# Layer hand-overs in a four-layer kernel: projections moved, first expert fetches moved, four weight buffers in layer 1, group norm by Ln and Exp

### Which function is being tuned?

```python
x = L0_attn_x
xn = _layernorm(x, axis=-1)
s = _L0_attn_ref(xn, ...)            # selective scan, then y @ W_out + b_out
g = _silu(_L0_ffn_ref(xn, ...))      # two of eight 3-matrix GELU experts per token
x = x + s * g
xn = _layernorm(x, axis=-1)
s = _L1_attn_ref(xn, ...)            # 16-head softmax attention; z @ Wout; xn + z
g = _silu(_L1_ffn_ref(xn, ...))      # two of eight SwiGLU experts per token
x = x + s * g
...                                  # layer 2: norm attention and 16 experts
xn = _layernorm(x, axis=-1)
s = _L3_attn_ref(xn, ...)
g = _silu(_L3_ffn_ref(xn, ...))      # attention, then one of eight ReLU experts
x = x + s * g

# end of _L3_attn_ref
g = jax.nn.silu(xg @ Wg)
y = _wkv6(r, k, v, w, time_faaaa)
mu = y.mean(-1, keepdims=True)
var = y.var(-1, keepdims=True)
yn = ((y - mu) / jnp.sqrt(var + LN_EPS)).reshape(b, t, c) * ln_w + ln_b
return yn * g @ Wo
```

### What does the change do?

Layer 0: the projection `scan_out` goes ahead of `combine`, and SyncE fetches the results in the projection's stage. Layer 1: the projection `o1` goes behind the experts, and the results are fetched in it; the first weights and rows of the experts are fetched by SyncE inside the attention, ahead of its last store; the weight ring is four deep, and the row ring lies in other memory. Layer 3: results are fetched in the group norm; the group norm takes exp(-0.5 ln(var + eps)) on ScalarE in place of a square root on ScalarE and a reciprocal on VectorE; the SiLU of g goes to the near part of `wkv`. All three expert stages end without the wait for landed results. At the start the row codes are issued ahead of the fill of the row table, the wait for codes goes to the scatter, and the selectors are cast in the stage `scan_in`.

```diff
@@ scan_inputs
         def _(pool):
+            pool.wait_ge(arrivals.coded, 16)
             pool.wait_ge(arrivals.filled, 16)
...
         def _(dve):
+            dve.wait_ge(arrivals.sel, 16)
+            nc.vector.tensor_copy(kit.sel[:, :, :].rearrange("p a b -> p (a b)"), flat_slots(kit, SEL_SLOT, 3)[0:96, 0:40 * P]).then_inc(cast, 1)
+            dve.wait_ge(cast, 1)
@@ experts_and_scan, and alike in both sorted expert stages
-            for r in range(2):
-                sp.wait_ge(arrivals.returned[r], 32 * ((n_blocks - 1 - r) // 2 + 1))
@@ combine (and alike in finish)
-        @block.sync
-        def _(sp):
-            for c in range(NC):
-                for k in range(top):
-                    from_rows = results_dram[k * TOK + c * CH:k * TOK + (c + 1) * CH].rearrange("(j p) n -> p j n", p=P)
-                    sp.dma_start(rows[:, k, c * per:(c + 1) * per, :], from_rows).then_inc(loaded[c], 16)
@@ attention
-            for p in range(n_pairs - STACKS - 1, n_pairs):
+            for p in range(n_pairs - STACKS - 1, n_pairs - 1):
                 store(p)
+            if scatter is not None:
+                scatter.start(sp)
+            store(n_pairs - 1)
@@ wkv, stage near
+        @block.scalar
+        def _(act):
+            for c in range(NC):
+                nc.scalar.activation(kit.chunk(g, c), kit.chunk(g, c), ACT.Silu)
@@ group_norm
+        @block.sync
+        def _(sp):
+            start(sp)
...
+            nc.scalar.preload_act_table_set("natural_log_exp_and_others")
...
-                nc.scalar.activation(kit.chunk(stat, c), kit.bank(4 + c), ACT.Sqrt, bias=kit.c("eps_wkv")).then_inc(std_ready, 1)
-            for c in range(NC):
-                nc.scalar.activation(kit.chunk(g, c), kit.chunk(g, c), ACT.Silu).then_inc(silu_done, 1)
+                nc.scalar.activation(kit.chunk(stat, c), kit.bank(4 + c), ACT.Ln, bias=kit.c("eps_wkv")).then_inc(logged, 1)
+                act.wait_ge(logged, c + 1)
+                nc.scalar.activation(kit.chunk(stat, c), kit.chunk(stat, c), ACT.Exp, scale=-0.5).then_inc(rstd_ready, 1)
...
-                then(nc.vector.reciprocal(kit.chunk(stat, c), kit.chunk(stat, c)))
@@ Sorted
+E1_RING = 4
...
-        for b in range(E3_RING):
+        for b in range(self.ring):
             self.fetch_weights(sp, b)
         sp.wait_ge(self.scattered, 16 * NT * self.top)
         for b in range(E3_AHEAD):
             self.fetch_rows(sp, b)
@@ new
+def load_results(sp, returned, n_blocks, results_dram, top, rows, loaded):
+    per = NT // NC
+    for r in range(2):
+        sp.wait_ge(returned[r], 32 * ((n_blocks - 1 - r) // 2 + 1))
+    for c in range(NC):
+        for k in range(top):
+            from_rows = results_dram[k * TOK + c * CH:k * TOK + (c + 1) * CH].rearrange("(j p) n -> p j n", p=P)
+            sp.dma_start(rows[:, k, c * per:(c + 1) * per, :], from_rows).then_inc(loaded[c], 16)
@@ start_rows
-            act.dma_start(by_lines(slots_dram).bitcast(U32), by_lines(fill_dram)).then_inc(arrivals.filled, 16)
             act.dma_start(tokens.rearrange("p k j n -> p (k j) n")[:, :, P:P + 1].bitcast(U32),
                           codes_dram.unsqueeze(2), allow_slow_non_contiguous=True).then_inc(arrivals.coded, 16)
+            act.dma_start(by_lines(slots_dram).bitcast(U32), by_lines(fill_dram)).then_inc(arrivals.filled, 16)
@@ layer0
-    await_rows(kit, arrivals)
     sort_tokens(kit, "r0", ...)
-    cast_selectors(kit, arrivals, SEL_SLOT)
     scan_inputs(...)
     experts_and_scan(...)
-    combine(kit, "c0", results_dram, TOP0, 0.5, ACT.Silu, rows_at=4, dst=2)
-    project(kit, "scan_out", [(3, "W_out", 12, "b_out", None)])
+    project(kit, "scan_out", [(3, "W_out", 12, "b_out", None)], start=load)
+    combine(kit, "c0", arrivals.results0, TOP0, 0.5, ACT.Silu, rows_at=4, dst=2)
@@ layer1
     attention(kit, "a1", ...)
-    project(kit, "o1", [(3, "o1", RES, None, XN)], start=way.start)
     experts_swiglu_sorted(kit, "e1", way, BLOCKS0, work_at=6, blocks_at=7)
-    combine(kit, "c1", results_dram, TOP0, 1.0, ACT.Silu, rows_at=8, dst=4, weights=weights)
+    project(kit, "o1", [(3, "o1", RES, None, XN)], start=load)
+    combine(kit, "c1", arrivals.results1, TOP0, 1.0, ACT.Silu, rows_at=8, dst=4, weights=weights)
@@ layer3
-    group_norm(kit, "gn", 9, 3, 4, 6)
+    group_norm(kit, "gn", 9, 3, 4, 6, start=load)
     project(kit, "o3", [(RES, "Wo", 9, None, None)])
-    finish(kit, "fin", results_dram, rows_at=5, ...)
+    finish(kit, "fin", arrivals.results3, rows_at=5, ...)
```

More of the change, by code:

```diff
@@ L143, in __init__ @@
         self.returned1, self.rows1 = sems("rows_returned1_", 2), sems("rows_loaded1_", E3_ROWS)
-        self.experts = [[], sems("experts1_loaded", E3_RING), sems("experts2_loaded", 1),
+        self.experts = [[], sems("experts1_loaded", E1_RING), sems("experts2_loaded", 1),
                         sems("experts3_loaded", E3_RING)]
         self.filled3, self.coded3, self.scattered3 = (sems(n, 1)[0] for n in ("slots_filled3_", "rows_coded3_", "rows_scattered3_"))
+        self.results0, self.results1, self.results3 = (sems(n, NC) for n in ("results0_loaded", "results1_loaded", "results3_loaded"))
         self.returned3, self.rows3 = sems("rows_returned3_", 2), sems("rows_loaded3_", E3_ROWS)
@@ L175, in _ @@
             sp.wait_ge(arrivals.small, 16)
[L178 to L186, removed]
 def start_experts(kit, name, sources, cols, landed):
@@ L308, in scan_inputs @@
         neg_abs, exped, logged, own, a_exp = map(st.sem, ("neg_abs", "exped", "logged", "own", "a_exp"))
-        high_ready, rest_ready, middle_ready = map(st.sem, ("high", "rest", "middle"))
+        high_ready, rest_ready, middle_ready, cast = map(st.sem, ("high", "rest", "middle", "cast"))
         block = st.block()
@@ L965, in _, with combine @@
                     give_back(i - 2)
-def combine(kit, name, results_dram, top, scale, func, rows_at, dst, weights=None):
+def combine(kit, name, loaded, top, scale, func, rows_at, dst, weights=None):
     nc = kit.nc
-    rows = flat_slots(kit, rows_at, top).rearrange("p (k j n) -> p k j n", k=top, n=P)
+    rows = result_rows(kit, rows_at, top)
     per = NT // NC
     with Stage(kit, name) as st:
-        loaded = [st.sem(f"loaded{c}") for c in range(NC)]
         summed, weighted = st.sem("summed"), st.sem("weighted")
@@ L1608, in wkv_inputs, with wkv @@
                                   (g, "Wg", g, None, None)], start=way.start)
-def wkv(kit, name, r, kk, v_in, v, w, y, rd, t0, t1, head_decay, tail_decay, key_even, key_odd, v_tok):
+def wkv(kit, name, r, kk, v_in, g, v, w, y, rd, t0, t1, head_decay, tail_decay, key_even, key_odd, v_tok):
     nc = kit.nc
@@ L1778, in _ @@
                     way.fetch_weights(sp, b)
-            for r in range(2):
-                sp.wait_ge(way.returned[r], 32 * ((n_blocks - 1 - r) // 2 + 1))
         @block.tensor
@@ L1933, in _, with group_norm @@
                 way.give_back(b, rows_out[b % 2])
-def group_norm(kit, name, y, square, stat, g):
+def group_norm(kit, name, y, square, stat, g, start):
     nc = kit.nc
     with Stage(kit, name) as st:
-        mean_ready, centered, squared, var_ready, std_ready, own = map(st.sem, ("mean", "centered", "squared", "var", "std", "own"))
-        silu_done = st.sem("silu")
+        mean_ready, centered, squared, var_ready, rstd_ready, own = map(st.sem, ("mean", "centered", "squared", "var", "rstd", "own"))
+        logged = st.sem("logged")
         block = st.block()
+        @block.sync
+        def _(sp):
+            start(sp)
         @block.tensor
@@ L1975, in _ @@
             for c in range(NC):
-                dve.wait_ge(std_ready, c + 1)
-                then(nc.vector.reciprocal(kit.chunk(stat, c), kit.chunk(stat, c)))
+                dve.wait_ge(rstd_ready, c + 1)
                 then(nc.vector.scalar_tensor_tensor(kit.chunk(y, c), kit.chunk(y, c), kit.w("ln_w"), kit.chunk(stat, c), ALU.mult, ALU.mult))
-                dve.wait_ge(silu_done, c + 1)
                 nc.vector.scalar_tensor_tensor(kit.chunk(y, c), kit.chunk(y, c), kit.w("ln_b"), kit.chunk(g, c), ALU.add, ALU.mult)
@@ L2003, in __init__ @@
         self.landed, self.rows_landed, self.returned = landed, rows_landed, returned
+        self.ring = len(landed)
     def begin(self, pool):
@@ L2014, in weights @@
     def weights(self, b):
-        r = b % E3_RING
+        r = b % self.ring
         return self.kit.experts[:, r * self.cols:(r + 1) * self.cols]
@@ L2019, in rows @@
         r = b % E3_ROWS
-        return self.kit.slot(self.rows_at)[:, r * 2 * TAGGED:(r + 1) * 2 * TAGGED].rearrange("p (h n) -> p h n", n=TAGGED)
+        return self.rows_at[:, r * 2 * TAGGED:(r + 1) * 2 * TAGGED].rearrange("p (h n) -> p h n", n=TAGGED)
     def await_weights(self, engine, b):
-        engine.wait_ge(self.landed[b % E3_RING], 16 * (b // E3_RING + 1))
+        engine.wait_ge(self.landed[b % self.ring], 16 * (b // self.ring + 1))
     def await_rows(self, engine, b):
```

(38 more changed lines are left out.)

### What did one profiled run look like?

The page is one execution under the profiler, slowest core; times in us unless marked ns, Lnnn a source line. Parts: engine busy times, 40 slices in busy tenths (PEclk is TensorE's granted clock), DMA queues, the critical chain, the costliest instruction groups (busy, mean ns, idle before and its releaser), DMA issues. The chain is left out here.

```text
span 2061.2 us, 30969 instructions
## 1 busy us (share of the span) xinstructions
PE 1642.8 (80%) x11260; PEld 846.9 (41%) x11260; DVE 1362.7 (66%) x1762; ACT 1043.8 (51%) x1780; POOL 491.7 (24%) x627
## 2 busy tenths in 40 slices
PE   4279989865599999968589697599999957796983
PEld 3057767754122222257357243212222223264761
DVE  3465666634699999644355554599999936486446
ACT  2366656633279999912222223359999931201222
POOL 0724444430144334225000000122332203000220
PEclk7589999987689999989699698679999977796996
DMA  4434444420232220045200000132221000100321
GB/s 164 139 124 138 146 136 128 136 90 1 27 41 37 38 40 20 14 118 175 79 0 1 0 0 0 17 39 29 30 30 21 10 4 21 45 1 3 117 88 41
DMA packets 82409, 117.89 MB, mean 57 GB/s; under 512 B 29264, under 2 KB 55888, under 8 KB 78704
## 3 DMA queue, kind: packets, MB, share of 16 engines
q1 hardware_dynamic: 63280, 98.54, 18.9%
q0 software_dynamic: 14656, 13.81, 2.2%
q10 hardware_dynamic: 4320, 3.55, 0.6%
HBM read 84.23 MB, written 22.39 MB: 52 GB/s over the span
## 5 line engine op out<-in xcount | busy, mean ns | idle before, releaser
L1304 ACT ACTIVATE slots<-psum 128x512 f32<-128x512 f32 x1024 | 556.4, 596 | 107.6 <-PE psum L1186 91.1
L1247 DVE TENSOR_REDUCE scratch<-psum 128x1 f32<-128x1024 f32 x512 | 587.1, 1216 | 26.3 <-PE psum L1172 24.4
L1172 PE MATMUL psum<-slots 48*128 48x512 bf16 x1024 | 333.1, 410 | 45.7 <-DMA slots<-experts 35.0
L1151 PE MATMUL psum<-slots 128*32 128x256 f32 x4096 | 326.9, 392 | 13.1 <-ACT slots L1160 13.1
L1186 PE MATMUL psum<-slots 51*128 51x512 bf16 x1024 | 312.7, 386 | 0.2
L798 PE MATMUL psum<-slots,experts 128*128 128x256 f32 x920 | 224.2, 401 | 11.4 <-ACT slots L870 11.4
L798 PEld LDWEIGHTS psum<-slots,experts 128*128 128x128 f32 x920 | 182.2, 203 | 46.9 <-ACT slots L870 14.6
L1172 PEld LDWEIGHTS psum<-slots 48*128 48x128 bf16 x1024 | 60.4, 95 | 287.2 <-DVE scratch L1247 198.4
L1151 PEld LDWEIGHTS psum<-slots 128*32 128x32 f32 x4096 | 82.4, 108 | 230.6 <-ACT slots L1304 120.8
L1224 POOL DMA_DIRECT2D slots<-scratch x256 | 144.9, 576 | 54.0 <-DVE scratch L1237 48.6
L2046 POOL DMA_INDIRECT results<-slots x76 | 72.8, 957 | 326.0 <-DVE slots L1909 236.3
(11 more groups left out here) (303 smaller groups left out, 2503.4 us busy)
## 6 DMA issues: line engine op xcount, KB each, us to landing
experts<-experts_in SPq DMA_DIRECT2D x23, 1026.0 KB, 5.0
experts<-experts_in SPq DMA_DIRECT2D x23, 384.0 KB, 3.2
experts<-experts_in SPq DMA_DIRECT2D x15, 578.0 KB, 3.9
slots<-slots SPq DMA_DIRECT2D x61, 129.0 KB, 3.0
experts<-experts_in SPq DMA_DIRECT2D x23, 320.0 KB, 3.0
slots<-experts SPq DMA_DIRECT2D x128, 48.0 KB
experts<-experts_in SPq DMA_DIRECT2D x23, 258.0 KB, 3.3
slots<-results SPq DMA_DIRECT2D x20, 256.0 KB, 4.3
```

The costliest lines, as they stand in the source:

```text
L1151: last = nc.tensor.matmul(kit.bank(7)[32 * j:32 * j + 32, at:at + CH // 2], v[:, KT * b + t, h:h + 2, :], probs[:, (4 * g + j) % RING, at: ...
L1172: last = nc.tensor.matmul(kit.bank(2 * (n % 2) + c), qs[rows, r, t * P:(t + 1) * P], ks[rows, r, c * CH:(c + 1) * CH], start=True, stop=True)
L1247: nc.vector.tensor_reduce(neg_max[:, p % 2, a, t:t + 1], wide_a(n), AX.X, ALU.max, negate=True).then_inc(maxed, 1)
L1304: nc.scalar.activation(probs[:, u % RING, :], bank_b(u), ACT.Exp, scale=scale).then_inc(exped, 1)
```

### How fast was the old version?

| what | value |
|---|---|
| median of 3 runs | 2062.01 us (2055.57 to 2065.5) |
| the profiled execution: own time, span | 2063.06 us, 2061.2 us |
| busy share of the span: PE, DVE, ACT, POOL | 80%, 66%, 51%, 24% |
| mean granted TensorE clock | 0.867 |
| first layer norm: end of its last DVE operation | 21.75 us |
| row codes: issued by ACT, time to landing | 7.84 us, 19.6 us |
| layer 1's attention: last probabilities taken by ACT, last scaling on DVE ends | 873.66 us, 888.21 us |
| granted clock, layer 1's attention, 618 to 721 us | 1.00 |
| granted clock, first experts, 103 to 154.6 us | 0.81 |
| layer 1's experts, last scatter issued; first result fetch | 981.99 us; 986.04 us |
| layer 3's experts, last scatter issued; group norm's first matmul | 2006.26 us; 2009.08 us |

### What was predicted before the run?

It took hand-overs between stages, where one engine works and the rest wait, as what the change shortens; long attention and scan loops stay. Terms 7 + 4 + 6 + 5 + 19 = 41 us less gave 2021 us, between 2012 and 2032.

### Faster or slower?

The edit saved 1.5% of the run time.

| | before | after |
|---|---|---|
| median of 4 runs | 2058.79 us (2049.62 to 2065.5) | 2025.81 us (2021.46 to 2027.87) |
| ratio to before, 95% interval | | 0.985 (0.9823 to 0.9877) |
| profiled execution: own time, span | 2063.06 us, 2061.2 us | 2025.89 us, 2023.9 us |
| mean granted TensorE clock | 0.867 | 0.873 |

What follows compares the result with a forecast made beforehand.

Steps and rivals of the forecast that it cites:

- 34 had been forecast: Gains after the start: 4 us in layer 0, 6 and 5 in layer 1, 19 in layer 3.
- Start: forecast 7 us less: First stages up to the scan: no wait for codes before the sort, 4 us, and cast beside other work, 3 us.
- the sort's wait for the codes (4 us): At the start: without this wait the sort's first matmul comes near 24 us instead of 27.92, 4 us less.
- the cast's stage (3 us): At the start: the cast, 2.82 us in a stage of its own, goes beside other work, 3 us less.
- Layer 0: forecast 4 us less: Layer 0's hand-over: projection to gating, 4.8 us, moves under the results' return and fetch; 4 us net, as combine starts later.
- Layer 1's start: forecast 8 us less: Layer 1's experts: early fetches let them start behind the last scaling, 888.21 us, instead of at 896.92; 8 us less.
- 2 given back for a cold clock and a later combination: Layer 1: 2 us lost to a cold clock and combine's later start, leaving 6 us of gain.
- Four weight buffers: forecast 5 us of the 8.7 us of waits: Layer 1's experts: a fourth buffer saves 5 us of PE's 8.7 us weight wait; rest stays with rows and scatter.
- Layer 3: forecast 14 + 3 + 2 us less: Group norm: reciprocals and table load off the chain, 14 us; finish's first transpose waits less, 3; no landed-results wait, 2.
- the 2 us for the removed wait for landed results: Layer 3: the group norm starts without the wait for landed results, 2 us less.

### Why was the prediction right in the whole and wrong in a large part?

The forecast was 41 us less, 2021 us; the median fell by 33.0 us, from 2058.79 to 2025.81, and the profiled executions differ by 37.3. The direction was argued and came out. That the size came out too is in part luck: a miss of 11.2 us at the start met 41.5 us of gains elsewhere, where 34 had been forecast.

The main cause of the gain is that waits and chains at the hand-overs were taken out: 13.3 us in the group norm, 8.8 us in layer 1's experts by the fourth weight buffer, 8.4 us ahead of these experts, 5.6 us behind layer 0's, and 4.1 us between the output projection and the last stage. The main loss is the first stage, where the new order of two DMAs put 12.7 us ahead of everything.

**Start: forecast 7 us less, measured 4.2 us more. This step failed.** The prediction took the sort's wait for the codes (4 us) and the cast's stage (3 us) off the chain, and the traces show both: from the first layer norm's first matmul to the sort's it takes 14.0 us in place of 18.7, and from there to the next stage 18.5 in place of 22.3. What it passed over is the issue itself. The codes are 4096 separate words of 4 bytes (the profile after counts 4320 packets on ACT's queue in all), and a DMA issued behind them on that queue, the fill of the row table, held ACT for 13.01 us, to 21.18 us; ahead of them its issue had taken 0.61 us. The codes themselves, issued at 7.47 us, landed 15.0 us later, so the hold lasted nearly until then. As the layer norm can start only when ACT leaves the stage, its first matmul moved from 9.18 to 21.89 us. With the two DMAs put back in their old order it came at 9.47 us and the kernel took 2016.25 us, ratio 0.9791 to the kernel before; with the codes first and the fill issued by SyncE it came at 9.12 us and the kernel took 2009.28 us, ratio 0.9774. So it is neither the loads in flight nor the codes' packets as such, but the place behind them on the same queue.

The Trainium skill, "DMA: Bandwidth & Descriptors", section "Rules for kernel authors", says that a non-contiguous last dimension becomes one descriptor per element. The packet count agrees. The same page, section "Issuing engines are not separate DMA queues", says that starting DMAs from several engines saves only the time that a sequencer takes to start one, which is usually small beside the DMA itself. Here the issue of the fill took 13.01 us of the 24.0 us from its issue to its landing, and it was the largest single cost of the change.

**Layer 0: forecast 4 us less, measured 5.6 less.** The projection ran beside the fetch of results, as argued. It did not run beside their return: it started 4.10 us after the last scatter, and SyncE, which still waits for the landed results, issued its first fetch only 0.33 us later. What the forecast left out is TensorE's clock. Before, the 64 matmuls of the combination came after 11.65 us of idle time, ran at a granted clock of 0.50 (1.2 GHz) for about their first 5 us, and took 9.94 us; behind the projection they ran at 1.00 (2.4 GHz) and took 7.38. The projection, now first after the idle time, gave back 1.5 us of it (5.20 us in place of 3.67).

**Layer 1's start: forecast 8 us less, with 2 given back for a cold clock and a later combination; measured 8.4 less, with 0.7 given back.** The early fetches are what bought it: with them put back at the head of the expert stage, and the projection left behind the experts, the gap from the attention's last scaling to the first transpose was 9.1 us against 0.3. The clock did cost something, within the expert stage: TensorE came out of 15.65 us of idle time, at a granted clock of 0.50 until about 893 us, and from the first transpose to the first matmul of the experts' last matrix it took 6.8 us in place of 6.1. The combination came no later. From the last scatter to the gating it took 19.99 us in place of 19.97, as the projection runs while the results are fetched and the 64 matmuls behind it take 7.41 us in place of 9.47.

**Four weight buffers: forecast 5 us of the 8.7 us of waits, measured 8.8.** The prediction kept a part back for the rows and the scatter of results. With three buffers and all else as changed, the wait was 9.0 us again, the stretch 86.0 us in place of 76.3, and the kernel took 2036.0 us, ratio 0.990. So the weights were the limit. What the prediction had kept back for showed only on a small scale: with four buffers TensorE waited 2.0 us for rows, and VectorE waited four times, 4.5 us in total, for the scatter of results (0.9 us with three buffers).

**Layer 3: forecast 14 + 3 + 2 us less, measured 13.3 + 4.1 + 0.** With the square root and the reciprocals put back the kernel took 2036.8 us, ratio 0.9905, and the group norm 13.1 us longer; that step was right. The Trainium skill, "ScalarE: Activation LUTs", section "Table sets: the hidden batching unit", says that Ln and Exp share one set. The trace agrees: this stage has one table load of 1.28 us, beside the first matmuls, where the square root's load had lain in the chain. Of the 4.1 us the early fetch gave 3.4, near the 3 forecast: with the square root and the reciprocals put back and the fetch still early, the output projection's stage up to the next transpose took 7.51 us in place of 10.90. The other 0.75 us is the clock again: without the reciprocals TensorE is idle for 5.42 us ahead of the output projection in place of 19.73, its granted clock rises from 0.50 to 1.00 earlier in it, and the matmuls take 5.72 us in place of 6.46. The step that failed is the 2 us for the removed wait for landed results: from GpSimd's last scatter to the group norm's first matmul it takes 2.82 us before and 2.82 after. In layers 0 and 1 the gap behind the last scatter stayed as it was too, 4.07 and 4.05 us before (to SyncE's first fetch), 4.10 and 4.10 after (to the projection's first matmul). In layer 3 the first fetch, which still waits for the landed results, is issued 0.02 us after the next stage's first matmul. So something that comes no earlier than the landed results ends these stages; what it is was not tried.

**What is not explained.** The stretch with layer 1's sort and attention took 2.3 us more, and layers 2 and 3 took 2.0 us less, without a change that acts there. Layers 2 and 3 took between 994 and 1004 us in seven profiles; in the shortest one the granted clock of the last 200 us before the group norm was 0.90, in the changed kernel's 0.88. Whether the clock is the cause was not tried. Such differences are as large as two of the terms of the sum.

### What carries over to other kernels?

Before swapping two DMA issues, look at the one that comes second: behind a transfer of 4096 single words its issue held the engine here nearly until those words had landed, and a stage that ends only when every engine has left pays all of it. Read a wait for data as a limit only if the gap behind it differs from the gap without it; here three removed waits were worth nothing, while a fourth buffer was worth the whole wait that the trace had named. A fetch that must precede a stage belongs in the idle time of the stage before; moving the work that had hidden it gains nothing alone. When work is moved into an idle time, look at the granted clock too: here the moved projections took the slow start after the idle time, and the combinations behind them became 2.1 and 2.6 us shorter.

### What did the runs show of the hardware?

- The issue of a DMA of 2967 KB took 0.61 us ahead of the codes on ACT's queue and 13.01 us behind 4096 words of 4 bytes on the same queue; on SyncE's queue, at the same time, it took 0.65 us. The words landed 15.0 us after their issue.
- Behind GpSimd's last indirect DMA a stage took 2.8 to 4.1 us to end, the same with and without a wait for the landed results.
- After 11.65 us of idle time 64 matmuls of 128x128 f32 took 9.94 us, the first of them at a granted clock of 0.50; 1.11 us behind other matmuls they ran at 1.00 and took 7.38 us.
